# Graph network, tensor product: all 16 product planes of a step summed by TensorE, without VectorE's folds

**Profile.** One profiled execution on the slowest core, in us unless ns is written; L12 is line 12 of the kernel. 1 busy time (PEld: TensorE's weight loads), 2 busy tenths in 40 slices (PEclk: granted clock), 3 DMA queues, 4 the chain that ended last, 5 costly groups with the idle time before them and its releaser, 6 DMA issues. The chain is left out here.

```text
span 8618.8 us, 61009 instructions
## 1 busy us (share of the span) xinstructions
PE 3582.6 (42%) x15884; PEld 2454.1 (28%) x15884; DVE 5309.5 (62%) x7917; ACT 1920.4 (22%) x2576; POOL 6457.5 (75%) x6677
## 2 busy tenths in 40 slices
PE   1000000000000000000048888888888888888882
PEld 0000000000000000000035565556556556655561
DVE  4233333343333433333369999999999999999993
ACT  0123332233322333223201111111111111111110
POOL 7777777777777777777667777777777777777775
PEclk6555555555555555555579999999999999999996
DMA  7333334333343333433222222222222222222221
GB/s 302 102 107 110 116 114 122 107 110 115 113 124 107 110 112 114 121 112 110 63 52 69 70 66 67 68 69 67 68 70 68 66 68 70 66 66 68 70 66 29
DMA packets 364374, 796.10 MB, mean 92 GB/s; under 512 B 143582, under 2 KB 209998, under 8 KB 344638
## 3 DMA queue, kind: packets, MB, share of 16 engines
q1 hardware_dynamic: 99880, 491.45, 19.1%
q0 software_dynamic: 213216, 166.16, 9.1%
q10 hardware_dynamic: 51126, 136.22, 4.2%
HBM read 499.72 MB, written 293.61 MB: 92 GB/s over the span
## 5 line engine op out<-in xcount | busy, mean ns | idle before, releaser
L993 POOL DMA_INDIRECT feat<-scratch_h,src x3132 | 3089.6, 986 | 974.8 <-issue 954.3
L537 POOL DMA_INDIRECT kv<-scratch_kv,src_i x3132 | 2964.1, 946 | 959.3 <-issue 959.3
L1020 PE MATMUL psS<-prod,ident 128*128 128x288 f32 x7656 | 1981.3, 416 | 0.7 <-ACT red L1082 0.7
L1241 DVE TENSOR_TENSOR prod<-psR,ops 128x384 f32<-128x384 f32 (+1 forms) x3132 | 1917.4, 681 | 80.3 <-PE psR L1009 45.9
L804 PE MATMUL psA<-ident,tail 128*36 128x128 f32 x3 | 0.8, 414 | 3927.6 <-DVEq L829 3927.6
L1020 PEld LDWEIGHTS psS<-prod,ident 128*128 128x128 f32 x7656 | 1502.1, 197 | 419.3 <-issue 12.7
L1008 PE MATMUL psR<-whigh,stack 128*128 128x384 f16 x3132 | 1062.1, 340 | 541.8 <-DVE prod L1241 530.5
L804 PEld LDWEIGHTS psA<-ident,tail 128*36 128x36 f32 x3 | 0.3, 129 | 3927.7 <-DVEq L829 3927.7
L1009 PE MATMUL psR<-wlow,capped 128*128 128x384 f16 x3132 | 1062.7, 340 | 0.0
L689 DVE TENSOR_TENSOR qk<-psQ,kv 128x1728 f32<-128x1728 f32 x58 | 113.5, 1957 | 1466.1 <-DMA kv<-scratch_kv,src_i 1466.1
L1082 ACT ACTIVATE red<-psS,scales 128x288 f32<-128x288 f32 x348 | 174.2, 501 | 2377.8 <-PE psS L1023 2377.8
(11 more groups left out here) (254 smaller groups left out, 4035.8 us busy)
## 6 DMA issues: line engine op xcount, KB each, us to landing
w_row<-in_wT SPq DMA_DIRECT2D x116, 864.0 KB
stack<-scratch_hid SPq DMA_DIRECT2D x174, 576.0 KB, 4.3
scratch_state<-out ACTq DMA_DIRECT2D x58, 1080.0 KB
kv<-scratch_kv,src_i POOLq DMA_INDIRECT x3132
qin<-scratch_qexp SPq DMA_DIRECT2D x58, 864.0 KB, 4.4
scratch_hid<-high SPq DMA_DIRECT2D x116, 432.0 KB, 11.0
scratch_hid<-low SPq DMA_DIRECT2D x116, 432.0 KB, 12.0
feat<-scratch_h,src POOLq DMA_INDIRECT x3132
```

Source lines behind the costliest of these rows:

```text
L537: nc.gpsimd.indirect_dma_start(kv[b][:, t, :], None, a["kv"], bass.IndirectOffsetOnAxis(ap=src_i[b][:, t:t + 1].bitcast(U32), axis=0)).the ...
L993: nc.gpsimd.indirect_dma_start(feat[h][:, t, :], None, a["h2"], bass.IndirectOffsetOnAxis(ap=src_i[b][:, h * PACK + t:h * PACK + t + 1].bi ...
L1020: nc.tensor.matmul(into, ident[:, :], prod[r][:, :, j, :], start=(n == 0), stop=False)
L1241: v.tensor_tensor(to[:, :, :, lo:lo + n], psR[:, g % 2, :, frm:frm + n * JC].rearrange("p t (j u) -> p t j u", j=JC), ops[j % 2][:, ts, x ...
```

**Timings so far.**

| what | before |
| --- | --- |
| time, median of 3 runs | 8617.04 us (8613.68 to 8624.97) |
| profiled execution, its own time | 8620.85 us |
| its span | 8618.8 us |
| busy over the span | PE 42%, DVE 62%, ACT 22%, POOL 75% |
| 7000 to 7500 us, in the tensor product | PE 436.58 us, DVE 456.70, ACT 89.75, POOL 382.04 |
| granted TensorE clock there | 0.97 |
| a gather that meets nothing, in the timeline | 0.94 us, and 0.30 us of issue before it |

**Computes.**

```python
R = relu(abs_distances[:, None] @ w1 + b1) @ w2 + b2          # radial weights of an edge
Y = spherical_harmonics(rel_vec)
Fj = features[src]                                            # gathered by edge
for i, (mo, lo) in enumerate(RS):                             # RS = [(8, 0), (8, 1)]
    for j, (mi, li) in enumerate(RS):
        ...
            acc = acc + _NORM[i] * jnp.einsum('euv,ef,evi,ofi->euo', Rb[..., k], Yf, Fb, C)
out = out.at[dst].add(msg)                                    # sum by destination
```

**Patch.**

`fold` goes, and with it the semaphore `prod_ready` and the constant `FOLDS`. The sum of a step goes over all 16 planes in order, after the one wait for the step's products.

```diff
-FOLDS = (3, 2) * PACKS
@@ TensorE, sums(i, s)
                     pe.wait_ge(sum_free, q + 2)
                     pe.wait_ge(prod_done, q * (3 * GROUPS) + 3 * GROUPS + 6)
-                    order = [j for j in range(FOLDS[s], JC) if not JC // 2 <= j < JC // 2 + FOLDS[s]]
-                    for n, j in enumerate(order):
-                        nc.tensor.matmul(into, ident[:, :], prod[r][:, :, j, :], start=(n == 0), stop=False)
-                    pe.wait_ge(prod_ready, q + 1)
-                    for j in range(FOLDS[s]):
-                        last_mm = nc.tensor.matmul(into, ident[:, :], prod[r][:, :, j, :], start=False, stop=(j == FOLDS[s] - 1))
+                    for j in range(JC):
+                        last_mm = nc.tensor.matmul(into, ident[:, :], prod[r][:, :, j, :], start=(j == 0), stop=(j == JC - 1))
                     last_mm.then_inc(sum_ready, 1)
@@ VectorE
-                def fold(i, j, s):
-                    q = i * (TURN * SPP) + j * SPP + s
-                    r = (j * SPP + s) % 2
-                    vec.wait_ge(prod_done, q * (3 * GROUPS) + 3 * GROUPS + 6)
-                    v.tensor_tensor(prod[r][:, :, 0:FOLDS[s], :], prod[r][:, :, 0:FOLDS[s], :], prod[r][:, :, JC // 2:JC // 2 + FOLDS[s], :], ALU.add).then_inc(prod_ready, 1)
@@ VectorE, body(i, first, last)
                         products(i, j, 0, first)
-                        fold(i, j, 0)
                         products(i, j, 1, first)
-                        fold(i, j, 1)
```

More of the change, by code:

```diff
@@ L930, in tensor_product @@
         feat_free, frame_free, stored = sem("feat_free"), sem("frame_free4"), sem("stored4")
-        radial_ready, prod_done, prod_ready, sum_ready, sum_free = (sem(n) for n in (
-            "radial_ready", "prod_done", "prod_ready", "sum_ready", "sum_free"))
+        radial_ready, prod_done, sum_ready, sum_free = (sem(n) for n in (
+            "radial_ready", "prod_done", "sum_ready", "sum_free"))
         ops_copied, turned_ready, turned_copied, ops_free, flags_ready, red_free, scanned, run_copied = (sem(n) for n in (
```

**Outcome.** The edit hardly moved the run time (+0.22%).

| what | before | after |
| --- | --- | --- |
| time, median | 8623.02 us (21 runs, 8613.68 to 8634.42) | 8642.28 us (21 runs, 8640.78 to 8644.79) |
| ratio after to before, 95% interval | | 1.0022 (1.0015 to 1.0028) |
| profiled execution, its own time; its span | 8620.85 us; 8618.8 us | 8642.88 us; 8641.1 us |
| VectorE busy, 5000 to 8200 us | 2923.49 us | 2651.76 us |
| granted TensorE clock there | 0.97 | 1.00 |

The kernel is 0.22% slower, about 19 us. The mean length of a pack is taken from the starts of ScalarE's copy of `run` into `out`, which comes once a pack. It grew by 0.110 us, and 174 packs times that are 19.1 us: the whole difference is in the pack.

What follows compares the result with a forecast made beforehand. The prediction took TensorE's loop, 23.3 us plus 0.3 of clock loss, to replace GpSimd's 23.2 us a pack as the limit: 0.4 us over 174 packs, 70 us more, 8687 us, range 8615 to 8770.

Steps and rivals of the forecast that it cites:

- GpSimd is the limit before, at 23.2 us a pack: Tensor product: GpSimd's gathers and issue gaps fill the stretch, 1.292 us each, so 18 cost 23.2 us a pack.
- The folds stretch gathers, and without them GpSimd would need some 0.6 us less a pack: Tensor product: folds may own 0.6 of 0.85 us a pack of gather stretching; without them GpSimd could run at 22.6.
- The prediction's 1.73 us for a gather that begins in a fold: Tensor product: a GpSimd gather beginning during a VectorE fold takes 1.73 us, where most take 0.94.
- Five planes more make TensorE's loop 23.3 us at full clock: Tensor product: five added planes give TensorE 2.4 us a pack more, making its fixed-order loop 23.3 us at full clock.
- a share of 0.2: TensorE's loop in the tensor product: 0.2 us a pack allowed for handovers.
- With shorter waits I expect a smaller loss, some 0.3 us: TensorE's loop: clock loss, at 0.97 before, shrinks to some 0.3 us a pack, giving a 23.6 us loop.
- forecast 0.4 us a pack: Tensor product: TensorE's loop, 23.6 us, takes over from GpSimd's 23.2; over 174 packs, 70 us more.
- The strongest way to the other side: Tensor product: TensorE's loop runs faster than summed, GpSimd sets 22.6 to 22.9 us, about 8540 us; chance of faster 0.17.
- a sum of seven terms: TensorE's loop a pack: 1.15 + 3.64 + 0.98 + 7.7 + 1.95 + 7.7 + 0.2 = 23.3 us at full clock.

**Why the prediction was right in its direction and wrong in its size.**

The prediction was 8687 us, 70 us over the 8617.04 known then, with 8615 to 8770 as its range. The measured time, 8642.28 us, is 19 us over the 8623.02 of before. The way and the range held; the step was 3.6 times too large.

The tensor product runs in 174 packs of 18 edge slots. In each, GpSimd makes 18 gathers, TensorE makes six groups of radial weights, VectorE a product from each, and TensorE sums the products in two steps. The main cause of the result is that TensorE took over from GpSimd as what sets the pace of a pack, at nearly the same length: 23.37 us in place of 23.26, and 0.11 x 174 packs is 19 us. Two runs show the handover. With one of 18 gathers left out of each pack, the kernel before fell from 8628 to 8538.5 us, and the kernel after stayed where it was, at 8642.6.

**GpSimd is the limit before, at 23.2 us a pack: right.** The prediction read this from the gathers' busy time and their issue gaps, which together filled the stretch. Measured were 23.26 us. VectorE was busier, 91%, and wasn't the limit.

**The folds stretch gathers, and without them GpSimd would need some 0.6 us less a pack: right, a little large.** With the folds taken out and nothing added, the pack went to 22.75 us, 0.50 less, and the kernel to 8550.6 from 8628.2 us. Gathers took 961 ns in place of 987. The prediction's 1.73 us for a gather that begins in a fold is one long case; all 240 of them took 1.22 us on average, which over the usual 0.94 is 0.49 us a pack. In the changed kernel itself the mean only fell to 972 ns, so that GpSimd would need some 23.0 us a pack there; why it gained less was not tested. The Trainium skill, "GPSIMD Engine Reference", section "Key points", says that GpSimd shares its SBUF interfaces with VectorE and contends with VectorE instructions that have two SBUF inputs. The trace agrees: before, all gathers but one over 0.96 us began in a fold or in an addition into `seed`, and none of the 1109 that began in a product, which reads PSUM, was longer.

**Five planes more make TensorE's loop 23.3 us at full clock: right.** Each term came out nearly as summed: 7.76 us for 16 planes against 7.7, 3.74 for two products with their handovers against 3.64 and a share of 0.2, and 23.37 in all against 23.3. The idea behind it was right too: a group of radial weights waits until VectorE has used up the group two before it, so TensorE's loop holds VectorE's third and fourth product of a pack, and whatever stands between them. With 16 planes and both folds still made, unread, the kernel took 8929.6 us; with the same folds moved behind the products, 8645.2.

**"With shorter waits I expect a smaller loss, some 0.3 us" of clock: this step failed.** It measured zero, at a granted clock of 1.00. The kernel before ran at 0.97, which is 0.7 us of a pack, and I scaled that down without a reason for the 0.3. But the loss isn't a share of the work. It comes as single falls to half the clock, 1.7 us each. In the kernel before, all 15 falls from 5000 to 5800 us came at TensorE's longest wait in a pack, 1.74 us for the fold and the product behind it, ahead of the last radial group of the pack (radial 5); after the change there were none. The change took the fold out of that wait, which left 0.64 us. That alone isn't the whole of it: with the folds taken out and no planes added, where GpSimd still set the pace and TensorE waited up to 3.5 us for products, the granted clock was 0.98. With TensorE setting the pace, its longest wait for a product is 1.0 us. Of the forecast 0.4 us a pack, 0.3 was this term; without it the forecast would have been 0.1 us a pack, some 17 us. That this comes so near the measured 19 is partly luck: it is the difference of two sums, TensorE's 23.3 and GpSimd's 23.2, which were each short by 0.06 or 0.07 us. Where the fold was left in the loop beside the 16 planes, nearly every third pack was 1.7 us longer (26.15 against 24.46), 0.54 us a pack on average. So the change paid for 2.4 us of new work on TensorE's loop with three things. The fold that left the loop gave 1.06 us, and the falls of the clock that went away gave 0.7. The rest was room under GpSimd's pace: with 17 gathers the kernel before took 22.73 us a pack, 0.53 less than GpSimd's 23.26. Together that is 2.3 us, and the 0.11 that is left is what the pack grew by. I counted the first and the third, and the second only in part.

The Trainium skill, "TensorE: Matmul & The Clock Gate", section "What's actually happening", names two states of the clock, 1.2 and 2.4 GHz, with recent activity deciding. The trace agrees: the granted clock was 0.50 for 3 us after the long wait and 1.00 around it. With the folds left beside 16 planes, the waits were the same in the packs with a fall and in those without; what makes it fall in some and not in the others was not tested.

**The strongest way to the other side, GpSimd at 22.6 to 22.9 us a pack and about 8540 us: did not come**, but its numbers are those of the run with the folds taken out alone (22.75 us, 8550.6). It would have needed TensorE's loop to be 0.5 to 0.6 us shorter.

**What to carry to other kernels.**

Before work is moved from one engine to another, write down the closed loop of the engine that receives it, with every product of another engine that it waits for, and compare the loop with the pace that the present limit sets; here a sum of seven terms gave 23.3 us against a measured 23.37. While the giving engine has slack, its work counts only where it stands in that loop: beside the changed kernel the same two folds cost 287 us where they stood and 3 us behind the products, where they filled half of VectorE's slack. Don't scale a clock loss by a mean: look for the wait that it follows, and ask if the change makes this wait shorter, and which engine's pace sets the waits that are left.

**What the runs showed of the hardware that I had not expected.**

The granted clock falls on quite short waits. With 16 planes and the folds made but unread, TensorE was busy for over 20 of 24.5 us, its longest waits were 1.0 and 1.74 us with a radial group between them, and the clock still went to half for 3 us in nearly every third pack. With one addition of 0.46 us in the loop in place of the fold of 1.06, 3 packs of 133 were longer than the rest; with none, no pack of 136.

The pattern was regular there: 24.46, 24.46, 26.15 us, over and over. Three packs are also a chunk of the program, with loads of its own, but the chunk isn't the cause by itself: in the kernel before with 17 gathers, where TensorE's loop sets the pace too, four packs of 23.5 to 23.7 us were followed by five of 22.0, over and over. In the kernel before, where GpSimd did, packs varied from 22.0 to 25.9 us without moving the mean, 23.26 us, which is 18 gathers.
